# Linear attention in two interleaved pairs: the norms and the two-layer network of one pair ahead of the other pair's attention parts

## The chip, the cores and the metric

The program runs on one core of one Trainium2 chip. All data is float32. The number looked at is the device time of one execution in microseconds (us); the kernel before takes 1393.8 us (median of 3 runs, 1392.89 to 1394.4). One execution was also profiled: every instruction of every engine has a start and a duration in its trace. TensorE (PE) multiplies, VectorE (DVE) and ScalarE (ACT) work elementwise, GpSimd (POOL) does some elementwise work and gathers, SyncE (SP) issues transfers. Each engine works through its own list of instructions; the lists are tied together by semaphores.

## The reference, cut to what matters

An audio tower: a gated attention layer, softmax attention with a mixture of experts, then four layers of linear attention, then a second mixture of experts. The change is in the four linear-attention layers. Each of them computes, for 8 sequences of 371 frames (worked on as 376 frames x 8 positions in 8 lanes, 128 channels):

```python
Q = (src @ Wq + bq).reshape(s, b, NHEAD, dk)
K = (src @ Wk + bk).reshape(s, b, NHEAD, dk)
V = (src @ Wv + bv).reshape(s, b, NHEAD, dk)
phiQ = jax.nn.elu(Q) + 1.0
phiK = jax.nn.elu(K) + 1.0
context = jnp.einsum('sbhd,sbhe->bhde', phiK, V)
out = jnp.einsum('sbhd,bhde->sbhe', phiQ, context)
denom = jnp.einsum('sbhd,bhd->sbh', phiQ, phiK.sum(0))
attn = (out / (denom[..., None] + EPS_ATTN)).reshape(s, b, d)
out = _layernorm(src + attn @ Wo + bo, g1, be1)
ffn = jax.nn.relu(out @ W1 + bf1) @ W2 + bf2
return _layernorm(out + ffn, g2, be2)
```

In the tower the attention runs over the 8 sequences of one frame (the kernel's SEQ), so the frames are independent of each other, and the kernel may cut them into lanes as it likes.

## The kernel before, in words

The frames are cut into 8 lanes of 47 frames x 8 sequences = 376 columns. Four lanes are in work at a time (a group g, two groups in all), as two pairs: pair 0 is lanes 0 and 1, pair 1 is lanes 2 and 3. A lane owns two banks of PSUM and its own buffers in SBUF. A task t is one layer of one pair: pair p = t % 2, layer t // 2 % 4, group t // 8. There are 16 tasks.

A task has two halves. `attention(t)` has the parts

- project: matmuls with Wk and Wq; ACT takes the exponentials (L1499); DVE makes phi of both (L2083, L2087) and the sums of the keys (L2091); POOL multiplies queries by these sums (L676) and masks the keys of the odd heads (L679)
- values: matmuls with Wv; DVE adds the bias (L2102). For the even tasks DVE also folds a mean into the layer's weights here (L2107, L2109, L2111)
- sums: the denominators, one matmul per lane that needs POOL's L676; ACT makes the reciprocal (L1505, L1508)
- scores0, scores1: 48 matmuls of 64x64 for lane 0 and lane 1 of the pair. Each fills all four banks of the pair, and DVE then masks it into SBUF (L2119, twice per lane). scores1 must wait until lane 0's mask has read the banks
- outputs: 96 small matmuls (L1122) on what both masks left, so it must wait for lane 1's mask; DVE multiplies by the reciprocal (L2129)

and `rest(t)` has the parts

- wo: L1218 and L1219, the residual and the output projection; ACT squares the result (L1467)
- var0: the mean of squares; ACT takes logarithm and exponential (L1471, L1473); DVE applies the norm (L2137) and its gain (L2140)
- up0, up1: the first layer of the network; ACT takes the relu (L1524)
- down: the second layer with the residual (L1240, L1243); ACT squares (L1467)
- var1: as var0; its L2140 gives the x of the pair's next layer.

A matmul of float32 is two records in the trace, so "x8" of project is 4 matmuls. L713 is the line of a helper that most of PE's matmuls share; the shapes tell them apart (128x376 with `lay` are project, up0 and up1; 128x376 with `cst` are var0, var1 and sums; 128x128 are values; 16x64 are the scores).

The generator `lane_parts()` gives the order, and PE, ACT and DVE all walk through the same one, each emitting its own instructions of every part. From the second task on, step t places attention(t) of one pair among rest(t-1) of the other pair: a[0] to a[5] are project, values, sums, scores0, scores1, outputs, and b[0] to b[5] are wo, var0, up0, up1, down, var1. All steps start with a[0], b[0]; the order of the other ten is the line L467. Step 8 (the change of group) and the last one have orders of their own and don't use L467, so it is used by 14 steps: t = 1 to 7 and 9 to 15. Step t = 9 has in addition the choice of experts after b[0], step 10 a placement. POOL walks only over the tasks (`key_products`); SP loads the weights of each layer when the layer two before has ended.

Of the kernel before, what the change touches and what calls it, by code (L numbers as in the profile page):

```python
# [149 lines left out]
def audio_tower(nc, cst_d, xcol_d, gat_d, smx_d, w1_d, b1_d, w2_d, b2_d, lay_d, gate1_d, wa_d, wb_d, wc_d, out_d):  # L150
# [11 lines left out]
    with ExitStack() as ctx:  # L162
# [244 lines left out]
        def task(t):  # L407

            return t % 2, t // 2 % LAYERS, t // 2 // LAYERS
# [13 lines left out]
        def attention(t):  # L423
            return [("project", t), ("values", t), ("sums", t), ("scores0", t), ("scores1", t), ("outputs", t)]

        def rest(t):
            return [("wo", t), ("var0", t), ("up0", t), ("up1", t), ("down", t), ("var1", t)]

        def enter(g, p):
            return [("in_center", (g, p)), ("in_var", (g, p))]  # L430

        def leave(g, p):
            return [("out_center", (g, p)), ("out_var", (g, p)), ("out_turn", (g, p))]
# [7 lines left out]
        def lane_parts():  # L441

            yield from enter(0, 0)
            yield from attention(0)[:1] + enter(0, 1) + attention(0)[1:]
            for t in range(1, TASKS + 1):
                p, layer, g = task(t)
                if t < TASKS and layer == 0 and g > 0:
                    if p == 0:
                        a = rest(t - 1)
                        b = leave(g - 1, 0) + enter(g, 0)  # L450
                        yield from (a[0], b[0], a[1], b[1], a[2], a[3], b[2], a[4], b[3], a[5], b[4])
                        a, b = attention(t), leave(g - 1, 1) + enter(g, 1)
                        yield from (a[0], b[0], a[1], b[1], a[2], b[2], a[3], b[3], a[4], b[4], a[5])
                        continue
                a = attention(t) if t < TASKS else []
                b = rest(t - 1)
                if not a:
                    c = leave(g - 1, 0)
                    yield from (b[0], c[0], b[1], c[1], b[2], b[3], c[2], b[4], b[5])
                    yield from leave(g - 1, 1)  # L460
                    continue
                yield from (a[0], b[0])
                if layer == 0 and g > 0:
                    yield "gate_exp", g - 1
                if layer == 1 and p == 0 and g > 0:
                    yield "place", g - 1
                yield from (a[1], b[1], a[2], b[2], b[3], a[3], b[4], a[4], b[5], a[5])  # L467

        def by_seq(ap):
            return ap.rearrange("p (t s) -> p s t", s=SEQ)  # L470
# [237 lines left out]
        def _(pe):  # L708
# [403 lines left out]
            def lane_outputs(t, i):  # L1112
# [12 lines left out]
                last.then_inc(sem("lin_pv"), 1)  # L1125

            for what, at in lane_parts():
                if what in ("in_center", "out_center"):
                    g, p = at
# [124 lines left out]
        def _(act):  # L1254
# [214 lines left out]
            def rstd(name, l, b, count):  # L1469
# [3 lines left out]
                go(l_buf(l, "r1")[:, 0:NT], l_buf(l, "r1")[:, 0:NT], ACT.Exp, scale=-0.5).then_inc(sem(name + "_rstd"), 1)  # L1473

            for what, at in lane_parts():
                if what in ("in_center", "out_center", "in_var", "out_var"):
                    g, p = at
# [55 lines left out]
        def _(dve):  # L1533
# [493 lines left out]
            pending = iter(())  # L2027

            for what, at in lane_parts():
                if what == "in_center":  # L2030
                    pass
# [187 lines left out]
```

## Time and profile before

| | before |
|---|---|
| time, median of 3 | 1393.8 us |
| time of the profiled execution | 1391.77 us |
| its span, first to last instruction | 1389.8 us |
| PE busy | 1171.0 us, 84% |
| DVE busy | 791.5 us, 57% |
| ACT busy | 653.5 us, 47% |
| POOL busy | 294.1 us, 21% |
| mean granted clock of TensorE | 0.918 |
| stretch of the linear attention | about 696 to 1150 us |

The busy time counts work alone. A row of the timeline is one or several like instructions that follow each other on an engine: start, duration, engine, line, operation, output and input, count, and in brackets how long the engine stood idle before, and whose work ended that wait. "issue" means that nothing in the profile explains the wait. The granted clock is 1.00 at 2.4 GHz and 0.50 at 1.2 GHz.

### The profile page before, as it was taken

What the parts mean: (1) busy time and instruction counts of PE and PEld (TensorE: products, weight loads), DVE (VectorE), ACT (ScalarE), POOL (GpSimd) and SP (SyncE); (2) the same over time, 40 slices, a digit from 0 to 9 for tenths busy, and PEclk for the clock granted to TensorE, in tenths of its full rate; (3) what the DMA queues carried; (4) which work ended last, traced back from release to release, by engine and by line L of the source; (5) the groups of instructions that cost most, each with busy time, mean ns of one, the idle gap of its engine ahead of it and who ended that gap; (6) DMA issues with size and microseconds to landing.
All of it is one profiled execution on the core that took longest, in us unless ns stands there. A gap on an engine that the chain in (4) does not pass through costs nothing.

```text
span 1389.8 us, 33123 instructions
## 1 busy us (share of the span) xinstructions
PE 1171.0 (84%) x13172; PEld 813.1 (59%) x13173; DVE 791.5 (57%) x1627; ACT 653.5 (47%) x1079; POOL 294.1 (21%) x329
## 2 busy tenths in 40 slices
PE   6697987879999998878688899978899885999982
PEld 3454544545555555767355555545555554999981
DVE  3786868565666642535556566466756644444445
ACT  3454544434555445544334545444444543555540
POOL 1202112002121240141511212011222413304206
PEclk9899999889999987989689999989999996999995
DMA  7000000031000000121500000000001001212212
GB/s 271 18 1 1 0 1 0 1 120 18 2 2 2 2 22 25 47 84 47 204 3 20 2 20 20 1 19 2 19 14 32 15 11 44 71 45 72 64 38 90
DMA packets 42030, 51.02 MB, mean 37 GB/s; under 512 B 8464, under 2 KB 36112, under 8 KB 40624
## 3 DMA queue, kind: packets, MB, share of 16 engines
q1 hardware_dynamic: 37296, 39.77, 8.7%
q0 software_dynamic: 4608, 9.45, 2.3%
q8 instruction: 95, 1.56, 0.5%
q14 instruction: 31, 0.25, 0.1%
HBM read 31.93 MB, written 17.27 MB: 35 GB/s over the span
## 4 chain that ended last, share of the span: by engine, by line
PE 65%; DVE 17%; ACT 7%; issue 5%; POOL 4%; DMA 2%; DVEq 0%; ACTq 0%; SPq 0%; POOLq 0%
PE ps L713 35%; PE ps L1070 6%; PE ps L1243 3%; PE ps L1122 3%; DVE big L2119 2%; POOL big L637 2%; PE ps L791 2%; PE ps L781 2%; ACT big L1281 2%; PE ps L1240 2%; PE ps L987 2%; PE ps L984 2%; PE ps L970 1%; PE ps L998 1%; DVE big L2140 1%
## 5 line engine op out<-in xcount | busy, mean ns | idle before, releaser
L713 PE MATMUL ps<-big 16*64 16x64 f32 (+6 forms) x5616 | 328.0, 286 | 38.6 <-ACT big L1436 12.3
L713 PEld LDWEIGHTS ps<-big 16*64 16x64 f32 (+4 forms) x5616 | 271.6, 160 | 108.2 <-issue 48.5
L713 PE MATMUL ps<-big,cst 128*128 128x376 f32 (+3 forms) x400 | 160.7, 526 | 52.1 <-ACT big L1369 21.9
L713 PEld LDWEIGHTS ps<-big,cst 128*128 128x128 f32 x400 | 73.3, 205 | 111.0 <-ACT big L1369 31.2
L1281 ACT ACTIVATE big<-ps 128x744 f32<-128x744 f32 (+1 forms) x96 | 75.6, 788 | 91.0 <-PE ps L713 90.0
L1568 DVE TENSOR_REDUCE big<-ps 128x2 f32<-128x742 f32 (+1 forms) x96 | 88.6, 928 | 49.3 <-PE ps L713 37.1
L1070 PE MATMUL ps<-big 128*128 x832 | 113.0, 279 | 3.2 <-DVE big L1923 1.4
L2119 DVE TENSOR_TENSOR big<-ps,cst 128x768 f32<-128x768 f32 x64 | 58.3, 953 | 97.1 <-PE ps L713 97.1
L713 PE MATMUL ps<-big,lay 128*128 128x376 f32 x256 | 102.4, 537 | 12.9 <-DVE big L2140 7.7
L1436 ACT ACTIVATE big<-big 128x1024 f32 (+1 forms) x104 | 92.7, 892 | 39.6 <-PE ps L713 26.2
L637 POOL DMA_INDIRECT big<-slot_y,slot_no x72 | 68.1, 945 | 194.6 <-DMA slot_y<-big 173.9
L1070 PEld LDWEIGHTS ps<-big 128*128 128x128 f32 x832 | 102.2, 194 | 5.4 <-issue 4.3
L627 POOL DMA_INDIRECT slot_x<-big,slot_no x72 | 69.5, 966 | 138.2 <-DVE tile_expert L1860 117.7
L676 POOL TENSOR_TENSOR big<-big 128x376 f32<-128x376 f32 x32 | 26.5, 827 | 338.0 <-DVE big L2091 338.0
L1912 DVE COPY big<-ps 128x128 f32<-128x128 f32 x102 | 29.3, 287 | 104.7 <-PE ps L1042 103.2
L649 POOL TENSOR_TENSOR big<-big 128x744 f32<-128x744 f32 x28 | 42.0, 1501 | 207.6 <-ACT big L1281 207.6
L713 PEld LDWEIGHTS ps<-big,lay 128*128 128x128 f32 x256 | 48.9, 206 | 59.0 <-DVE big L2140 27.9
L1467 ACT ACTIVATE big<-ps,lay_shift 128x376 f32<-128x376 f32 x64 | 36.8, 575 | 96.9 <-PE ps L1243 66.6
L603 POOL TENSOR_TENSOR big<-big,cst 128x371 f32<-128x371 f32 x32 | 37.1, 1189 | 205.5 <-ACT big L1369 205.5
L1471 ACT ACTIVATE big<-ps,cst 128x376 f32<-128x376 f32 x80 | 45.3, 566 | 50.8 <-PE ps L713 50.2
L1499 ACT ACTIVATE big<-ps,lay 128x376 f32<-128x376 f32 x64 | 36.8, 575 | 64.9 <-PE ps L713 62.5
L1452 ACT ACTIVATE big<-ps 128x512 f32<-128x512 f32 x64 | 38.2, 597 | 46.9 <-PE ps L713 46.9
(227 smaller groups left out, 1981.9 us busy)
## 6 DMA issues: line engine op xcount, KB each, us to landing
big<-slot_x SPq DMA_DIRECT2D x26, 256.0 KB
slot_y<-big SPq DMA_DIRECT2D x26, 256.0 KB
lay<-in_lay SPq DMA_DIRECT2D x8, 581.0 KB, 3.8
slot_x<-h_all SPq DMA_DIRECT2D x4, 1024.0 KB, 13.2
big<-in_w SPq DMA_DIRECT2D x2, 2048.0 KB, 10.7
big<-in_xcol SPq DMA_DIRECT2D x8, 289.8 KB
big<-in_wa SPq DMA_DIRECT2D x1, 2048.0 KB, 7.8
big<-in_wb SPq DMA_DIRECT2D x1, 2048.0 KB, 12.2
```

The source lines that it names most:

```text
L627: pool.indirect_dma_start(out=slot_x[0:n_tiles * P, :], out_offset=by_slot(slot_no[:, column:column + 1]), in_=rows[:, j, :], in_offset=No ...
L637: pool.indirect_dma_start(out=fetched[:, q, :], out_offset=None, in_=slot_y[0:n_tiles * P, :], in_offset=by_slot(slot_no[:, at:at + 1]))\
L649: nc.gpsimd.tensor_tensor(s_buf("ex2", u % 3, 2).rearrange("p (r q) -> p r q", r=STRIPS), both[:, :, 0, :], both[:, :, 1, :], ALU.add).the ...
L713: return mm(out, w, x, start=True, stop=True)
L1070: last = mm(ps[7][:, 0:P], hid[:, u, f * P:(f + 1) * P], ffn[1 + stage][:, bass.ds(e, 1), f * P:(f + 1) * P].rearrange("p e f -> p (e f)") ...
L1122: last = mm(bank1(l, b)[r * ROW:(r + 1) * ROW, j * H:(j + 1) * H], l_buf(l, "vz")[block_rows, v:v + ROW], l_buf(l, "sm")[block_rows, a:a + H],
L1243: last = mm(bank1(l, 0)[:, 0:NT], CL.of(w, "w2")[:, f * P:(f + 1) * P], l_buf(l, f"e{f}")[:, 0:NT], start=False, stop=(f == 1))
L1281: go(ex_of(u, 2 * h, 2 * h + 2)[0:m, :].rearrange("p (r c) -> p r c", r=2), psum[0:m, 4 * 512:6 * 512].rearrange("p (r c) -> p r c", r=2)[ ...
L1436: go(wup[:, k % 2 * 2:k % 2 * 2 + 1 + stage, :], weights[:, :, bass.ds(e, 1), :].rearrange("p i e f -> p i (e f)"), ACT.Copy).then_inc(sem ...
L1471: go(l_buf(l, "r1")[:, 0:NT], bank1(l, b)[:, 0:NT], ACT.Ln, bias=eps).then_inc(sem(name + "_rstd"), 1)
L1568: nc.vector.tensor_reduce(spare, banks[:, :, 0:T], AX_X, ALU.max, negate=True).then_inc(sem("maxes"), 1)
L2119: last = tt(l_buf(l, "sm").rearrange("p (r x q) -> p r x q", r=4, q=HALF)[:, 2 * half:2 * half + 2], strips[:, 2 * half:2 * half + 2, 0:TP ...
```

## The change: one line of the order

```diff
@@ -464,7 +464,7 @@
                     yield "gate_exp", g - 1
                 if layer == 1 and p == 0 and g > 0:
                     yield "place", g - 1
-                yield from (a[1], b[1], a[2], b[2], b[3], a[3], b[4], a[4], b[5], a[5])
+                yield from (b[1], a[1], b[2], b[3], a[2], b[4], a[3], b[5], a[4], a[5])
```

By name, a step was: project, wo, values, var0, sums, up0, up1, scores0, down, scores1, var1, outputs. It is now: project, wo, var0, values, up0, up1, sums, down, scores0, var1, scores1, outputs. Nothing is added or taken away, no semaphore is changed, and the lists of PE, ACT and DVE move together.

PE, one step from wo's last matmul to the next project. `ps` is PSUM, `big` the large SBUF buffer, `lay` the layer's weights, `cst` constants. Before:

```order
L713 MATMUL ps<-lay,big 128x128 x6
L713 MATMUL ps<-big,cst 128x376 x4
L713 MATMUL ps<-big,lay 128x376 x4
L713 MATMUL ps<-big 64x64 x48
L1240 MATMUL ps<-big,cst 128x376
L1243 MATMUL ps<-big,lay 128x376 x2
L1240 MATMUL ps<-big,cst 128x376
L1243 MATMUL ps<-big,lay 128x376 x2
L713 MATMUL ps<-big 64x64 x48
L713 MATMUL ps<-big,cst 128x376 x2
L1122 MATMUL ps<-big 32x64 x96
```

The same stretch of PE's list now:

```order
L713 MATMUL ps<-big,cst 128x376 x2
L713 MATMUL ps<-lay,big 128x128 x6
L713 MATMUL ps<-big,lay 128x376 x4
L713 MATMUL ps<-big,cst 128x376 x2
L1240 MATMUL ps<-big,cst 128x376
L1243 MATMUL ps<-big,lay 128x376 x2
L1240 MATMUL ps<-big,cst 128x376
L1243 MATMUL ps<-big,lay 128x376 x2
L713 MATMUL ps<-big 64x64 x48
L713 MATMUL ps<-big,cst 128x376 x2
L713 MATMUL ps<-big 64x64 x48
L1122 MATMUL ps<-big 32x64 x96
```

The two matmuls of var0 now stand ahead of the values, the two of sums behind up0 and up1, and down (L1240, L1243) ahead of the first scores. var1's two matmuls stand between the two scores, and the second scores directly ahead of the outputs.

DVE, an odd step, from the key sums to the product with the reciprocal. L2102 is the values' bias, L2137 and L2140 are a norm, L2119 is the mask, L2129 belongs to outputs. Before:

```order
L2091 TENSOR_REDUCE big<-big 128x47 x2
L2102 TENSOR_TENSOR big<-ps,lay 128x12x16 x4
L2137 SCALAR_TENSOR_TENSOR big<-ps,lay_shift,big 128x376
L2140 TENSOR_SCALAR big<-big,lay 128x376
L2137 SCALAR_TENSOR_TENSOR big<-ps,lay_shift,big 128x376
L2140 TENSOR_SCALAR big<-big,lay 128x376
L2119 TENSOR_TENSOR big<-ps,cst 128x768 x4
L2137 SCALAR_TENSOR_TENSOR big<-ps,lay_shift,big 128x376
L2140 TENSOR_SCALAR big<-big,lay 128x376
L2137 SCALAR_TENSOR_TENSOR big<-ps,lay_shift,big 128x376
L2140 TENSOR_SCALAR big<-big,lay 128x376
L2129 TENSOR_TENSOR big<-ps,big 128x2x3x64 x2
```

The same stretch of DVE's list now:

```order
L2137 SCALAR_TENSOR_TENSOR big<-ps,lay_shift,big 128x376
L2140 TENSOR_SCALAR big<-big,lay 128x376
L2137 SCALAR_TENSOR_TENSOR big<-ps,lay_shift,big 128x376
L2140 TENSOR_SCALAR big<-big,lay 128x376
L2102 TENSOR_TENSOR big<-ps,lay 128x12x16 x4
L2119 TENSOR_TENSOR big<-ps,cst 128x768 x2
L2137 SCALAR_TENSOR_TENSOR big<-ps,lay_shift,big 128x376
L2140 TENSOR_SCALAR big<-big,lay 128x376
L2137 SCALAR_TENSOR_TENSOR big<-ps,lay_shift,big 128x376
L2140 TENSOR_SCALAR big<-big,lay 128x376
L2119 TENSOR_TENSOR big<-ps,cst 128x768 x2
L2129 TENSOR_TENSOR big<-ps,big 128x2x3x64 x2
```

The norm of var0 moved ahead of the values' bias (and so, in an even step, ahead of the three fold instructions behind it). The norm of var1, four instructions, moved from behind both masks to between them.

## Rows read from the trace of the kernel before

**Rows 1.** Waits, 696 to 1150 us: total us, times, longest.
```profile
PE ps L1122 <- issue: 16.0, 8, 2.4
...
PE ps L1122 <- DVE big L2119: 8.8, 16, 1.9
...
PE ps L713 <- POOL big L676: 7.8, 12, 1.1
PE ps L713 <- DVE big L2140: 7.7, 10, 1.7
```
**Rows 2.** The same stretch: busy us of PE, PEld, DVE, ACT, POOL; clock; DMA.
```profile
696.00:1150.00 454.00, 394.25 (x7123) 248.16 (x7114) 274.20 (x519) 219.71 (x413) 86.98 (x84) 0.95 0.05 14
```
**Rows 3.** Timeline of step 3, odd: start us, duration us.
```profile
758.24 2.79 PE L713 MATMUL ps<-big,lay 128*128 128x376 f32 x8
...
763.40 1.50 PE L713 MATMUL ps<-lay,big 128*128 128x128 f32 x12
763.60 0.57 ACT L1467 ACTIVATE big<-ps,lay_shift 128x376 f32<-128x376 f32 x1 [0.63 <-PE ps L1219]
763.82 0.99 DVE L2091 TENSOR_REDUCE big<-big 128x47 f32<-128x376 f32 x2
...
764.74 2.06 PE L713 MATMUL ps<-big,cst 128*128 128x376 f32 x6
765.57 0.57 ACT L1471 ACTIVATE big<-ps,cst 128x376 f32<-128x376 f32 x1 [1.40 <-PE ps L713]
...
766.73 0.61 DVE L2137 SCALAR_TENSOR_TENSOR big<-ps,lay_shift,big 128x376 f32<-128x376 f32 x1 [0.87 <-ACT big L1473]
...
768.17 3.19 PE L713 MATMUL ps<-big,lay 128*128 128x376 f32 x8
...
768.67 0.47 DVE L2140 TENSOR_SCALAR big<-big,lay 128x376 f32<-128x376 f32 x1
...
771.29 1.25 PE L713 MATMUL ps<-big 16*64 16x64 f32 x96
772.48 0.90 PE L1240 MATMUL ps<-big,cst 128*128 128x376 f32 x2
...
776.47 1.26 PE L713 MATMUL ps<-big 16*64 16x64 f32 x96
...
777.65 1.53 PE L713 MATMUL ps<-big,cst 128*128 128x376 f32 x4
777.76 1.82 DVE L2119 TENSOR_TENSOR big<-ps,cst 128x768 f32<-128x768 f32 x2 [3.35 <-PE ps L713]
...
779.64 1.65 PE L1122 MATMUL ps<-big 64*32 64x64 f32 x143 [0.46 <-DVE big L2119]
779.75 0.61 DVE L2137 SCALAR_TENSOR_TENSOR big<-ps,lay_shift,big 128x376 f32<-128x376 f32 x1 [0.16 <-ACT big L1473]
...
781.81 0.55 DVE L2129 TENSOR_TENSOR big<-ps,big 128x384 f32<-128x384 f32 x1
```
**Rows 4.** Timeline of PE, step 4, even.
```profile
783.77 2.79 PE L713 MATMUL ps<-big,lay 128*128 128x376 f32 x8
...
797.79 1.25 PE L713 MATMUL ps<-big 16*64 16x64 f32 x96
...
806.13 2.11 PE L1122 MATMUL ps<-big 64*32 64x64 f32 x192 [0.45 <-DVE big L2119]
```
**Rows 5.** Timeline of PE, the first task, with no rest beside it.
```profile
702.06 2.93 PE L1122 MATMUL ps<-big 64*32 64x64 f32 x192 [1.92 <-DVE big L2119]
```
**Rows 6.** Timeline of PE: project behind two other gaps in the outputs.
```profile
732.67 3.96 PE L713 MATMUL ps<-big,lay 128*128 128x376 f32 x8
...
833.71 4.49 PE L713 MATMUL ps<-big,lay 128*128 128x376 f32 x8
```
**Rows 7.** Windows around one gap: columns as in rows 2.
```profile
730.00:732.00 2.00, 0.33 (x25) 0.33 (x32) 0.38 (x1) 0.00 (x0) 0.00 (x0) 0.91 0.00 0
732.00:734.00 2.00, 2.00 (x49) 1.33 (x31) 0.56 (x1) 0.00 (x0) 0.00 (x0) 0.50 0.03 8
```

## The prediction

> **What bounds the kernel now.** The waits of the linear-attention stretch come first. PE stands in it for 16.0 us in gaps called "issue" within the outputs (8 of 16), 8.8 us for DVE's mask ahead of the outputs, 7.8 us for POOL's key product ahead of sums, and 7.7 us for DVE's norm ahead of up0 [rows 1]. The windows then show how little is left: PE is busy 394 of 454 us, DVE 274, ACT 220 [rows 2]. So PE's list sets the pace, and a step costs its matmuls plus PE's waits. The reader is to see in the timeline of an odd step where these lie: from project (758.24) to scores0 (771.29) pass 13.05 us, the head; from scores0 to the outputs (779.64) 8.35 us, the tail, of which PE waits 0.46 [rows 3]. An even step has a head of 14.02 us (783.77 to 797.79) and a tail of 8.34 [rows 4]; its DVE also folds the weights ahead of var0's norm.
>
> **The step laid out anew.** The same durations, in the new order, from the start of project at 0, clock full.
>
> Head. Project and wo end at 5.16 (763.40, rows 3). var0 of lane 0 follows at once: its square is ready, as lane 1's, one later, starts at 763.60. That one ends at 764.17, so var0 of lane 1 starts at 6.0, after a wait of 0.2; a matmul of 376 columns costs 0.63 (the 4 of project and the 4 of wo in 5.16). The values take another 1.3 and end at 7.9. ACT starts 0.83 after var0 does (764.74 to 765.57), and DVE's L2137 follows 1.16 later (766.73): the norm of lane 0 starts at 7.15. DVE is free by then (L2091 ends at 764.81, that is 6.57). The four norm instructions take 766.73 to 769.14, 2.41, and the first network matmul may go 1.44 after their start (768.17) [rows 3]. So up0 of lane 0 starts at 8.6, after a wait of 0.7, and up0 of lane 1 at 9.6, after 0.4; up1 ends at 11.5. sums no longer waits for POOL and ends at 12.77. ACT has the reciprocals to make behind the four relus, eight instructions of under 0.6, and is through by about 14.8, beside down. In the even step the fold stands behind the norm and the bias on DVE and ends near 12.7, with no one waiting. The new head is 12.77 for both kinds: 0.28 us less for an odd step, 1.25 less for an even one.
>
> Tail. down takes 3.99 (772.48 to 776.47), scores0 1.19 (771.29 to 772.48) [rows 3]: scores0 now runs from 16.76 to 17.95. The mask starts 0.11 later (777.65 to 777.76) and takes 1.82: 18.06 to 19.88. var1 occupies PE until 19.2 only, so scores1, which needs the banks back, waits 0.7 and runs from 19.94 to 21.12. DVE does not go on to its mask. var1's norm stands first in its list; its input is ready at 17.95 + 0.83 + 1.16 = 19.95, just behind the first mask, and the four instructions take 779.75 to 781.81, 2.07 [rows 3]. The second mask runs from 22.02 to 23.84, and the outputs start at 23.90. PE has nothing between 21.12 and 23.90: a wait of 2.78 where before var1 filled all but 0.46. The new tail is 11.13, which is 2.78 more.
>
> Each odd step thus grows by 2.50 us and each even one by 1.53. Of the 14 steps that use the line 8 are odd: 8 x 2.50 + 6 x 1.53 = 29.2 us.
>
> What is moved but costs nothing: x of the next layer is ready earlier (norm at 22.0 instead of behind both masks), but the next project doesn't wait for it now either. SP's weight load is triggered by that x and starts earlier, beside the outputs; its first reader is more than a step away. POOL's queue is as it was. The experts' choice and placement in steps 9 to 11 put two small DVE instructions behind each part; those behind var1 now stand ahead of a mask on the path, an estimated 1 us in all (six of some 0.2), which I leave inside the range.
>
> **The clock.** A gap of about 2 us is enough to halve PE's clock here: the window behind the gap of step 1 shows 0.50, the one of the gap 0.91 [rows 7]. Project then takes 3.96 or 4.49 for 2.79 [rows 6, 4]. That is 1.2 and 1.7 more, 1.4 in the mean; it happened behind five of the eight gaps, of which the rows show the first and the worst. The new wait of 2.78 is longer than any of these gaps (2.4 at most, rows 1). The fall comes some 2 us into it and so catches the outputs: at half clock they took 2.93 instead of 2.11 [rows 5, 4], 0.8, with about 0.1 of project behind them, 0.9. In the 7 steps that keep their "issue" gap a second 1.4 follows in project. That is 14 x 0.9 + 7 x 1.4 = 22.4; before it was 5 x 1.4 = 7. The difference is 15; some steps will escape, so I take 13. Its bounds: nothing more than now (0), and both outputs and project at half clock in every step (outputs 0.8 and project 1.4 in 14 steps, less 7: 24).
>
> **Sum.** 29.2 + 13 = 42 us on the profiled execution's 1391.8 (its span and 2.0 around it): 1434. The median of the runs lies 2.0 above that execution, so 1436. The terms not seen in a row are the waits of the new order; from below, the wait ahead of the outputs can't be under the 1.92 that the first task shows, where a mask alone stands between scores1 and outputs [rows 5].
>
> Whether the norm really holds up the second mask hangs on the order in which DVE serves its list. The Trainium skill (TensorE: Matmul & The Clock Gate, on the array's architecture and the engine queues) says that VectorE and ScalarE take their instructions strictly first in, first out, and that only TensorE pulls weight loads ahead. By that rule the tail is the 11.13 above; could DVE take the ready mask first, the outputs would start at 23.11, and the sum would be 11 us less. No row before tells the two apart, since there the norm was always the later one.
>
> **Rivals.**
> - The clock gives nothing more: five dips before, about as many after. For it: three of the eight gaps left the clock alone (project took 2.79 behind the one of step 3, rows 4). Against: 2.78 is longer and stands close behind another wait of 0.7. Time: 1393.8 + 29.2 = 1423.
> - The "issue" gaps vanish because PE's supply of instructions catches up in the new wait. They lie in every second step at the same place, two thirds into the outputs (record 143 of 192, rows 3), so they go by position in the list, and that position does not move. For it: the wait is right ahead. Against: the gap comes 1.65 us into the outputs, after some 280 instructions, so what is missing was asked for within them. Seven gaps of 2.0 and their half-clock projects gone: 14 for the gaps and 9.8 x 0.9 for the dips, 1436 - 14 - 9 = 1413.
> - The waits of the head grow as well: the low clock lasts through project and wo, and POOL's work beside DVE stretches the norm. The upper bound of the clock term, 24, and 0.5 us per step more: 1393.8 + 29.2 + 24 + 7 = 1454.
> - Not slower: the supply is what counts. If the wait lets the supply run ahead for the whole of the next step, the 16.0 us of gaps and the 7 of their dips go (23), which leaves 6.2 of the 29.2; it ends below zero once the head gives 0.5 us more per step than laid out, of the 1.3 that it still holds in waits (0.2, 0.7 and 0.4). With all of them gone, 1393.8 + 6.2 - 18 = 1382. Against it speaks the position of the gaps, and that no dip at all may come from a wait of 2.8 us.
>
> On the second of these: the gap of step 3 begins 1.65 us after the outputs do, with 143 of 192 records done (rows 3). The Trainium skill (Runtime: NRT & Kernel Launch, Instruction fetch mechanics) says that an engine's instructions come in blocks of 256 and that the next block is fetched while the current one runs, mostly hidden. By that rule a stretch of waiting ahead of a dense one should give the fetch its time, the gaps would go, and the time would be that rival's 1413; the trace shows that in the densest stretch a fetch isn't hidden, which is why I leave it at a small chance.
>
> **How the numbers follow.** Forecast of 1436: 0.58. Clock unchanged, 1423: 0.18. Supply gaps gone, 1413: 0.08. Heavier, 1454: 0.11. Not slower, 1382: 0.03; 0.02 for what I don't see. Two runs of this kernel can be told apart from about 0.2%, 2.8 us. The range from 1415 to 1452 leaves out some 0.15 to 0.2. Slower 0.95, within 0.2% 0.02, faster 0.03.
>
> **What would show it.** Right: in the profile after, L1122 waits for DVE's L2119 ahead of nearly every outputs, some 2.8 us each, 35 to 42 us in all instead of 8.8, and PE's second scores for L2119 some 0.7; DVE's L2137 stands between the two masks; the waits for POOL's L676 at sums are gone; head about 12.8 us, tail about 11.1; the "issue" gaps are still there in every second step; the granted clock of the stretch falls from 0.95 to about 0.92. Wrong: a wait ahead of the outputs near 1.9 (the norm then doesn't hold the mask), issue gaps gone, a head over 13.5 (the network's start is not where I put it), or a clock as before. A time under 1410 or over 1455 would mean that the layout of the step itself is wrong.

## The result: 3.8% slower, and the profile after

The changed kernel takes 1445.8 us (median of 4 runs, 1443.67 to 1447.28) against 1393.35 us for the kernel before in the same comparison: ratio 1.0379, 95% interval 1.0357 to 1.0401. The forecast was 1436 us, in a range of 1415 to 1452.

The profiled execution of the changed kernel took 1443.67 us, its span is 1441.7 us, 51.9 more than before. The waits of PE in its linear attention, read as rows 1 (this window, 696 to 1210 us, holds the whole stretch, which has become longer):

```profile
PE ps L1122 <- DVE big L2119: 40.4, 16, 2.7
...
PE ps L1122 <- issue: 15.3, 8, 2.3
...
PE ps L713 <- DVE big L2119: 10.2, 16, 2.0
...
PE ps L713 <- DVE big L2140: 9.0, 14, 4.1
```

The wait of the outputs (L1122) for the mask (L2119) was 8.8 us in 16 tasks [rows 1] and is 40.4 us. The second scores now wait for the first mask: 10.2 us. The wait for POOL's L676 ahead of sums, 7.8 us before, is no longer among the waits. The wait for a norm ahead of up0 grew from 7.7 to 9.0, and its longest is 4.1. The gaps called "issue" in the outputs are the 8 they were, 15.3 us for 16.0.

Step 3 of the changed kernel, from project to the outputs, in the columns of rows 3:

```profile
764.64 3.83 PE L713 MATMUL ps<-big,lay 128*128 128x376 f32 x8
...
770.83 1.73 PE L713 MATMUL ps<-big,cst 128*128 128x376 f32 x4
...
772.40 1.50 PE L713 MATMUL ps<-lay,big 128*128 128x128 f32 x12
...
774.24 3.19 PE L713 MATMUL ps<-big,lay 128*128 128x376 f32 x8 [0.34 <-DVE big L2140]
...
777.27 1.42 PE L713 MATMUL ps<-big,cst 128*128 128x376 f32 x4
...
778.53 0.79 PE L1240 MATMUL ps<-big,cst 128*128 128x376 f32 x2
...
782.42 1.25 PE L713 MATMUL ps<-big 16*64 16x64 f32 x96
...
783.60 1.53 PE L713 MATMUL ps<-big,cst 128*128 128x376 f32 x4
783.71 1.82 DVE L2119 TENSOR_TENSOR big<-ps,cst 128x768 f32<-128x768 f32 x2 [7.44 <-PE ps L713]
...
785.67 1.24 PE L713 MATMUL ps<-big 16*64 16x64 f32 x96 [0.55 <-DVE big L2119]
785.69 0.61 DVE L2137 SCALAR_TENSOR_TENSOR big<-ps,lay_shift,big 128x376 f32<-128x376 f32 x1 [0.16 <-ACT big L1473]
...
787.76 1.82 DVE L2119 TENSOR_TENSOR big<-ps,cst 128x768 f32<-128x768 f32 x2
...
789.63 1.89 PE L1122 MATMUL ps<-big 64*32 64x64 f32 x143 [2.71 <-DVE big L2119]
```

The first mask ends at 785.53, DVE goes to the norm of var1 (785.69), although the second scores are done at 786.9, and begins the second mask only at 787.76. Two windows show the outputs behind it, with the clock third from last:

```profile
789.00:792.00 3.00, 1.89 (x143) 1.67 (x144) 1.13 (x2) 0.00 (x0) 0.00 (x0) 0.78 0.02 5
792.00:794.00 2.00, 0.86 (x49) 0.73 (x48) 0.00 (x0) 0.00 (x0) 0.00 (x0) 0.50 0.00 0
```

PE is idle to 789.63. Here the half clock does not come in that wait, but after it: the granted clock is 1.00 up to 789.6, and the 0.78 of the first window puts its fall at about 790.7, 1 us into the outputs. It then covers the rest of them and the project that follows.

```profile
786.90:789.60 2.70, 0.02 (x2) 0.00 (x0) 2.64 (x4) 0.00 (x0) 0.00 (x0) 1.00 0.00 0
```

The same holds where the outputs have no gap. Those of step 2 (762.21, 2.50 us) have none, and the project of step 3 behind them (764.64, above) still takes 3.83 for 2.79:

```profile
764.00:766.00 2.00, 2.00 (x52) 1.30 (x37) 0.56 (x1) 0.00 (x0) 0.00 (x0) 0.50 0.01 4
```

Over the stretch the granted clock is 0.89, in a window of 484 us that before had 0.94 (0.95 over the shorter one of rows 2).

**Where the 51.9 us lie.** The starts of the outputs cut the stretch into steps. Differences against before, in us: steps 1 to 7 give 1.9, 1.7, 4.0, 3.4, 4.6, 2.3, 4.6; step 9 gives 7.5; steps 10 to 15 give 3.1, 2.9, 2.8, 3.2, 2.7, 4.0. Together 48.4. Step 8, with its own order, gives 0.5, what lies behind the last outputs 0.5, and 2.5 were lost ahead of the stretch, where nothing was changed: this part varies by some us from one execution to the next (the first outputs start between 700.4 and 706.0 in the twelve profiles of this study). The experiments are therefore also compared by the time from the first to the last outputs, which one row per kernel shows. Before:

```profile
L1122 PE MATMUL ps<-big x3072: 212/217/315, 702.1 to 1122.5; 64*32 64x64 f32 x192
```

and after:

```profile
L1122 PE MATMUL ps<-big x3072: 212/308/315, 704.6 to 1174.3; 64*32 64x64 f32 x192
```

That is 420.4 us before, 469.7 us after, 49.3 more. The middle one of the three durations (median ns of one matmul record of the outputs) went from 217 to 308: most of the outputs now run at half clock.

### The profile page after: what moved, and what is told of

Same layout as the page of the kernel before. It is cut to its first block, busy times and chain, and to the rows that moved or that the text cites. A ratio compares the mean times of both kernels' runs of the same rounds, so it can differ in the third digit from the quotient of the medians.

```text
span 1441.7 us, 33123 instructions
## 1 busy us (share of the span) xinstructions
PE 1191.4 (83%) x13172; PEld 830.5 (58%) x13173; DVE 790.1 (55%) x1627; ACT 656.4 (46%) x1079; POOL 296.6 (21%) x329
## 4 chain that ended last, share of the span: by engine, by line
PE 66%; DVE 15%; ACT 8%; issue 5%; POOL 3%; DMA 2%; DVEq 0%; SPq 0%; ACTq 0%; POOLq 0%
PE ps L713 36%; PE ps L1070 6%; PE ps L1122 3%; PE ps L1243 3%; DVE big L2137 3%; DVE big L2119 2%; POOL big L637 2%; PE ps L791 2%; DVE big L2140 2%; PE ps L781 2%; ACT big L1281 2%; PE ps L1218 2%; PE ps L987 1%; PE ps L1219 1%; PE ps L984 1%
## 5 line engine op out<-in xcount | busy, mean ns | idle before, releaser
L713 PE MATMUL ps<-big,lay 128*128 128x376 f32 x256 | 114.2, 588 | 14.7 <-DVE big L2140 9.0
L1568 DVE TENSOR_REDUCE big<-ps 128x2 f32<-128x742 f32 (+1 forms) x96 | 88.6, 929 | 49.3 <-PE ps L713 37.1
L2119 DVE TENSOR_TENSOR big<-ps,cst 128x768 f32<-128x768 f32 x64 | 58.2, 952 | 100.3 <-PE ps L713 100.3
L676 POOL TENSOR_TENSOR big<-big 128x376 f32<-128x376 f32 x32 | 27.7, 866 | 382.2 <-DVE big L2091 382.2
L1122 PE MATMUL ps<-big 64*32 64x64 f32 x3072 | 44.8, 277 | 55.7 <-DVE big L2119 40.4
L713 PEld LDWEIGHTS ps<-big,lay 128*128 128x128 f32 x256 | 54.9, 232 | 61.4 <-DVE big L2140 24.7
L1122 PEld LDWEIGHTS ps<-big 64*32 64x32 f32 x3072 | 39.2, 128 | 60.2 <-DVE big L2119 43.1
```

The costliest lines, as they stand in the source:

```text
L713: return mm(out, w, x, start=True, stop=True)
L1122: last = mm(bank1(l, b)[r * ROW:(r + 1) * ROW, j * H:(j + 1) * H], l_buf(l, "vz")[block_rows, v:v + ROW], l_buf(l, "sm")[block_rows, a:a + H],
L1568: nc.vector.tensor_reduce(spare, banks[:, :, 0:T], AX_X, ALU.max, negate=True).then_inc(sem("maxes"), 1)
L2119: last = tt(l_buf(l, "sm").rearrange("p (r x q) -> p r x q", r=4, q=HALF)[:, 2 * half:2 * half + 2], strips[:, 2 * half:2 * half + 2, 0:TP ...
```

## The experiments

All times are medians of the runs of one comparison. Those of the kernel before were 1393.6 in the first comparison, 1394.3 in the second and 1393.7 in the third.

**The new head with the old tail.**

```diff
-                yield from (b[1], a[1], b[2], b[3], a[2], b[4], a[3], b[5], a[4], a[5])
+                yield from (b[1], a[1], b[2], b[3], a[2], a[3], b[4], a[4], b[5], a[5])
```

> The new head (var0, values, up0, up1, sums) with the old tail (scores0, down, scores1, var1, outputs). Theory (the loss sits in the tail): the head gives 0.28 us in 8 odd steps and 1.25 us in 6 even ones, 9.7 us, and step 9, where VectorE is late with the choice of experts, gives some 3.5 us back: 1387 us, wait of the outputs for the mask 0.46 each as before. Rival (the network moved ahead is itself what costs, by VectorE being later with the norm than with the values): 1400 us or more.

Measured 1410.2 us, ratio 1.0118 (1.0092 to 1.0144); first to last outputs 436.2 us, 15.8 more than before. By the number the rival seems to hold. The trace says something else:

```profile
776.49 1.24 PE L713 MATMUL ps<-big 16*64 16x64 f32 x96 [1.14 <-ACT big L1505]
```

This is scores0, and it waits 1.14 us for ScalarE's L1505. Waits of this kind add up to 16.7 us (15 of them, one of which, 0.8 us, the kernel before has too). The cut itself made this wait: without down between them, scores0 comes straight behind sums, and the reciprocal's first half, which must have read the bank, is queued on ACT behind four relus. From project (762.33) to the end of sums (775.35) it is 13.0 us here, where the sum said 12.77. The expectation missed in step 9 too: it does not get its time back with the old tail, but takes 36.6 us where the kernel before takes 30.3. So this run doesn't measure the head; it shows what down hides in the changed kernel. The head was measured again below.

**The old head with the new tail.**

```diff
-                yield from (b[1], a[1], b[2], b[3], a[2], b[4], a[3], b[5], a[4], a[5])
+                yield from (a[1], b[1], a[2], b[2], b[3], b[4], a[3], b[5], a[4], a[5])
```

> The old head with the new tail (down, scores0, var1, scores1, outputs). Theory: 14 steps x 2.78 us and 13 to 14 us of half clock: 1393 + 39 + 13 = 1445 us, about the time of the changed kernel, plus what its head gave and minus what its step 9 lost. Rival (the tail costs little by itself, the two together do): under 1425 us.

Measured 1445.7 us, ratio 1.0383 (1.0351 to 1.0415), the time of the whole change, as expected.

```profile
L1122 PE MATMUL ps<-big x3072: 212/310/313, 701.1 to 1175.8; 64*32 64x64 f32 x192
```

474.7 us, 54.3 more than before and 5.0 more than the changed kernel. The tail alone makes the loss. Between the two profiles the new head takes 5 us back from it: 8.7 us in the 13 steps other than 8 and 9, against a loss of 3.3 in step 9 (37.8 for 34.5). The medians of the two kernels do not tell them apart.

**The second mask ahead of var1's norm, on DVE alone.**

```diff
-        def lane_parts():
+        def lane_parts(masks_first=False):
...
-                yield from (b[1], a[1], b[2], b[3], a[2], b[4], a[3], b[5], a[4], a[5])
+                yield from (b[1], a[1], b[2], b[3], a[2], b[4], a[3]) + ((a[4], b[5]) if masks_first else (b[5], a[4])) + (a[5],)
...
-            for what, at in lane_parts():
+            for what, at in lane_parts(True):
```

> The changed kernel, but VectorE's list alone has the second mask ahead of var1's norm; TensorE's and ScalarE's lists are those of the changed kernel. Theory (the norm between the masks holds the outputs up): the wait ahead of the outputs falls from 2.71 to about 1.95 us, 14 x 0.79 = 11 us less, and a few us more from fewer stretches at half clock: 1430 to 1435 us. Rival (the second mask waits for TensorE only, and the norm is hidden): 1446 us as the changed kernel.

Measured 1421.9 us, ratio 1.0195 (1.0165 to 1.0225); first to last outputs 452.3 us, 17.4 less than the changed kernel. DVE and PE in step 3:

```profile
782.34 1.82 DVE L2119 TENSOR_TENSOR big<-ps,cst 128x768 f32<-128x768 f32 x2 [1.43 <-PE ps L713]
784.08 0.60 DVE L2137 SCALAR_TENSOR_TENSOR big<-ps,lay_shift,big 128x376 f32<-128x376 f32 x1
784.22 2.19 PE L1122 MATMUL ps<-big 64*32 64x64 f32 x143 [1.92 <-DVE big L2119]
```

The wait ahead of the outputs is 1.92, the value of rows 5, where nothing but a mask stands there either; the norm follows the mask and delays no one. The norm's place thus costs 0.79 us a step, 11 us. Of the other 6, 2.2 are shorter supply gaps (13.1 for 15.3). The rest, about 4, is put down to the clock behind a shorter wait; no run shows that by itself. The median fell by 24, to 8 us below the expected range; the single profile does not show why by so much. DVE does take its list in the written order: in the changed kernel the second scores were done at 786.9 and their mask began at 787.76, behind the norm. By the rule of strict first in, first out for ACT and DVE that the Trainium skill gives (TensorE: Matmul & The Clock Gate, section "Architectural detail: the array is 16× 32×32, not 1× 128×128") this is what had to happen, and the trace agrees.

**The wait filled with matmuls that nothing reads.**

```diff
                 elif what == "outputs":
+                    if t not in (0, 2 * LAYERS):
+                        pe.wait_ge(sem("n78_rstd"), 2 * norm4(t - 1, 1, 0) - 1)
+                        for _ in range(10):
+                            project(ps[4 * (1 - p) + 1][:, TP:512], K("ident"), K("ident"))
                     pe.wait_ge(sem("lin_masked"), t2(t, 1))
```

> The changed kernel with 10 matmuls of 128 columns, 2.1 us at full clock, into unused columns ahead of the outputs in the 14 steps, inside the wait of 2.71 us. They add work that nothing reads. Theory (14 us of the loss are half clock that this wait brings): the waits end when they did, the clock stays up, 1446 - 14 = 1432 us or a little less; the gaps called issue may lie elsewhere, since the list is longer. Rival (the clock costs little, the loss is the waits alone): 1446 us or, with the added matmuls on the path, up to 1450.

Measured 1427.6 us, ratio 1.0216 (1.0176 to 1.0256); first to last outputs 454.9 us, 14.8 less than the changed kernel, though it does 140 more matmuls. One step of it:

```profile
785.08 1.27 PE L713 MATMUL ps<-big 16*64 16x64 f32 x96 [0.55 <-DVE big L2123]
786.28 2.50 PE L713 MATMUL ps<-cst 128*128 128x128 f32 x20
789.03 2.18 PE L1122 MATMUL ps<-big 64*32 64x64 f32 x192 [0.26 <-DVE big L2123]
791.14 2.80 PE L713 MATMUL ps<-big,lay 128*128 128x376 f32 x8
```

The outputs start as long after the second scores as in the changed kernel (3.95 against 3.96 us), but take 2.1 us, and project 2.8. The granted clock of the window from 696 to 1180 us is 0.95, for 0.89 in the changed kernel. So the waits cost some 15 us through the clock, where 13 had been put into the sum, but the figure is rough. The longer list has 10 gaps with 17.8 us in place of 8 with 15.3, which hides 2.5 us of gain. And 4.1 us of the 14.8 lie in step 8, which has no filled wait in it and takes between 50.0 and 54.2 us in the twelve profiles. In the 13 steps other than 8 and 9 the gain is 8.9 us, about 12 once their 3.3 us of added gaps are allowed for.

**The changed kernel with the old order in step 9.**

```diff
-                yield from (b[1], a[1], b[2], b[3], a[2], b[4], a[3], b[5], a[4], a[5])
+                if layer == 0 and g > 0:
+                    yield from (a[1], b[1], a[2], b[2], b[3], a[3], b[4], a[4], b[5], a[5])
+                else:
+                    yield from (b[1], a[1], b[2], b[3], a[2], b[4], a[3], b[5], a[4], a[5])
```

> The changed kernel with the old order in step 9 alone, where VectorE is late with the choice of experts. Theory: that step goes back from 37.8 us to 30.3 us between the starts of the outputs, 7.5 us: 1438 us. Rival (the delay only moves on to the next step): 1443 us or more.

Measured 1438.2 us, ratio 1.0311 (1.0273 to 1.0349), as expected. In the profiles the step shrinks from 37.8 to 32.1 us (960.46 to 992.60), and the stretch from 469.7 to 464.2. The 1.8 us that are left over the 30.3 of before are in the main a project at half clock, 4.49 for 2.79, behind the gap of step 8's outputs. The changed kernel has the same slow project (964.05). What happens in step 9 of the changed kernel:

```profile
971.81 0.17 DVE L2007 TENSOR_SCALAR big<-big 128x12 f32<-128x12 f32 x1 [6.72 <-ACT big L1487]
...
978.01 0.59 DVE L2137 SCALAR_TENSOR_TENSOR big<-ps,lay_shift,big 128x376 f32<-128x376 f32 x1
...
979.72 5.44 PE L713 MATMUL ps<-big,lay 128*128 128x376 f32 x8 [4.09 <-DVE big L2140]
```

DVE stands 6.72 us at the choice of experts until ACT's exponential of the gate comes; all its work on project starts after that. Before, DVE was late as well (5.0 us at the same line), but PE had the values, var0 and sums to do in the meantime. Now up0 comes right after the values and needs the norm, which DVE reaches only at 978.01: PE stands 4.09 us, and up0 and up1 then run mostly at half clock, 5.44 for 3.19.

**The early norm with the old tail, step 9 as before.** The diff is against the kernel before.

```diff
-                yield from (a[1], b[1], a[2], b[2], b[3], a[3], b[4], a[4], b[5], a[5])
+                if layer == 0 and g > 0:
+                    yield from (a[1], b[1], a[2], b[2], b[3], a[3], b[4], a[4], b[5], a[5])
+                else:
+                    yield from (b[1], a[1], b[2], a[2], b[3], a[3], b[4], a[4], b[5], a[5])
```

> The kernel before with this order in 13 steps, step 9 left as it was: project, wo, var0, values, up0, sums, up1, scores0, down, scores1, var1, outputs. The norm of var0 is early as in the changed kernel, the tail is the old one, and up1 stands between sums and scores0, so that ScalarE's reciprocal has time (in the run with the new head and the old tail scores0 waited 1.1 us for it in each step). Theory: the head's 0.28 us in 7 odd steps and 1.25 us in 6 even ones, 9.5 us, are free of charge: 1384 us. Rival (the early norm has a price of its own): 1394 us or more.

Measured 1386.8 us, ratio 0.9948 (0.9927 to 0.9969); first to last outputs 412.2 us, 8.2 less than before. The early norm has no price of its own, but it is worth less than the 9.5 us of the sum: 2.7 of the 8.2 lie in step 8, whose order is that of before, and the 13 steps together give 5.8. At full clock, from project to scores0, an odd step gains 0.1 us (12.95 in step 3 for 13.05) and an even one about 1.2 (12.98 in step 14 for 14.15).

**The fold of the weights later on DVE.**

```diff
                             last.then_inc(sem("lv"), 1)
+                    elif what == "sums":
                         if p == 0:
```

> The kernel before with VectorE's fold of the weights (L2107, L2109, L2111) moved from the values to the part sums, that is behind var0's norm; nothing else is moved. Theory: the head of the 6 even steps was 0.97 us longer for the fold alone: 5.8 us less, 1388 us, and the even heads become 13.05 us. Rival (the even head is longer for GpSimd or the transfers): 1393 us.

Measured 1389.1 us, ratio 0.9963 (0.9944 to 0.9982), as expected. The head of step 4 is 13.06 us (780.76 to 793.82) for 14.02 before [rows 4]:

```profile
780.76 2.79 PE L713 MATMUL ps<-big,lay 128*128 128x376 f32 x8
...
790.70 3.20 PE L713 MATMUL ps<-big,lay 128*128 128x376 f32 x8
793.82 1.25 PE L713 MATMUL ps<-big 16*64 16x64 f32 x96
```

So 0.96 of the 1.25 us that the sum gives the early norm in an even step have nothing to do with the network's place: it is the fold that stood ahead of the norm.

**Lane 1's outputs behind the next project.**

```diff
+        def split(t):
+            return 0 <= t < TASKS - 1 and t not in (2 * LAYERS - 1, 2 * LAYERS)
...
-                yield from (a[0], b[0])
+                yield from (a[0],) + ((("outputs1", t - 1),) if split(t - 1) else ()) + (b[0],)
...
-                    for i in range(2):
+                    for i in range(1 if split(t) else 2):
                         lane_outputs(t, i)
+                elif what == "outputs1":
+                    lane_outputs(t, 1)
...
                                     ALU.min, ALU.add).then_inc(sem("phi"), 1)
+                            if i == 0 and split(t - 1):
+                                heads_of(t - 1, 1)
```

`heads_of(t, i)` is DVE's product with the reciprocal (L2129) for one lane, put into a function.

> The kernel before with lane 1's 48 matmuls of the outputs issued behind the next task's project in 13 steps (VectorE's product for lane 1 goes between its work on the two lanes of that project). Theory: the gaps called issue come because more than 256 records of TensorE's list lie in 2 us of outputs; with project between, they fall from 16.0 us to under 5, and the stretches at half clock with them: 1375 to 1382 us. Rival (the gaps don't depend on how dense the list is): as many gaps, and the split costs or gains nothing: 1393 us.

Measured 1377.9 us, ratio 0.988 (0.9851 to 0.9909), as expected. The gaps in the outputs fall from 8 to 3:

```profile
PE ps L1125 <- issue: 4.9, 3, 2.5
```

The two full ones, 2.15 and 2.52 us, stand in the outputs of tasks 7 and 8, which this kernel leaves whole; the third, in the last task (also whole), is 0.21.

**The list shifted by 48 records.**

```diff
+            for _ in range(12):
+                project(ps[7][:, 0:P], K("ident"), K("ident"))
             project(ps[7][:, 0:2 * LAYERS], K("center"), lay_b[:, :]).then_inc(sem("shift_sum"), 1)
```

> The kernel before with 12 matmuls that nothing reads (48 records) once, at the start of the linear attention; every later instruction of TensorE stands 48 records further on in its list. Theory (the gaps go by position in the list, in blocks of 256 records): they come 24 matmul records earlier in the outputs, behind about record 119 instead of 143, as many and as long; 1394 to 1397 us. Rival (they go by what the step does at that moment, such as a mask or a transfer): they stay behind record 143.

Measured 1392.6 us, ratio 1.0007 (0.9985 to 1.0029).

```profile
731.46 1.40 PE L1124 MATMUL ps<-big 64*32 64x64 f32 x118 [0.45 <-DVE big L2121]
733.16 0.99 PE L1124 MATMUL ps<-big 64*32 64x64 f32 x74 [0.31 <-issue]
756.44 2.03 PE L1124 MATMUL ps<-big 64*32 64x64 f32 x182 [0.45 <-DVE big L2121]
760.97 0.32 PE L1124 MATMUL ps<-big 64*32 64x64 f32 x10 [2.50 <-issue]
```

The gap of step 1 moved from behind record 142 to behind record 118, 24 matmul records earlier, which is what 12 matmuls are: the place in the list decides. But "as many and as long" was wrong. That gap shrank to 0.31 us, and a new one of 2.50 us stands at record 182 of step 2, which had none. In all there are 10 gaps with 17.0 us; the eight long ones now stand behind records 180 to 185, none of them in a task that had one before. Counting blocks of 256 records (128 of the matmul kind) explains both. A gap is full when the block boundary ahead of it lies inside the outputs too. In step 1 the shift moved the earlier boundary out of the outputs, into the wait and the parts ahead of them; in step 2 the shift brought a second boundary in, at 182 behind one at 54.

That these gaps are waits for instructions can be read from the DMA part of the profile, which has a queue for them. Before, over the whole span (transfers, MB, share of 16 engines):

```profile
q8 instruction: 95, 1.56, 0.5%
```

That is 16.4 KB each. From 696 to 1150 us it makes 57 transfers, while PE and PEld have 14237 records [rows 2], 250 to a transfer; and the kernel with the filled waits, whose list is 560 records longer, has 97 transfers for 95. In step 1 one starts at 728.7, 1.1 us into the outputs, and takes 1.4; PE goes on at 731.67, behind a gap of 2.38, 1.5 us after it has landed. In step 3 one starts at 780.7 and takes 0.9; PE goes on at 783.11, again 1.5 after. In the twelve profiles every gap called "issue" in the outputs, short or long, ends 1.2 to 1.6 us after such a transfer has landed. With the list shifted, that of step 1 starts at 730.8, ahead of the outputs (731.46), and the gap is short; that of step 2 starts at 758.1, 1.7 us into them, and the gap is 2.50.

**Both faster versions together.** The alternating order and the split outputs, against the kernel with the split.

```diff
-                yield from (a[1], b[1], a[2], b[2], b[3], a[3], b[4], a[4], b[5], a[5])
+                if layer == 0 and g > 0:
+                    yield from (a[1], b[1], a[2], b[2], b[3], a[3], b[4], a[4], b[5], a[5])
+                else:
+                    yield from (b[1], a[1], b[2], a[2], b[3], a[3], b[4], a[4], b[5], a[5])
```

> The two changes that were faster put together: the alternating order of the ten parts in 13 steps and lane 1's outputs behind the next project. They act at different places (the head; the supply in the outputs). If they add, 1394 x 0.9948 x 0.988 = 1370 us; if the split already took what the early norm gives (with it the head of the even steps waits 1.1 us for the norm), between 1372 and 1378 us.

Measured 1379.1 us, ratio 0.9914 (0.989 to 0.9938), not told apart from the split alone. The two gains do not add; the second of the two expectations is the nearer one, missed by 1 us. In step 2 the up0 of both lanes has a wait for the norm again (0.64 and 0.42 us); what in the combination brings it back was not tested. The split outputs with the old order, 1377.9 us, is the fastest version of this study.

## Why the prediction was right, and where it missed

**The tail was right.** Down to outputs was laid out as 11.13 us; the trace has 11.10 (778.53 to 789.63). The wait of 2.78 ahead of the outputs is 2.71, the one of 0.7 ahead of scores1 is 0.55. That the norm between the masks holds the outputs was the disputed step, and the run with the masks first settles it.

**The head was right at full clock.** 12.77 us was said; where the clock stays up it is 12.86 to 12.91 (in the two runs with the masks first and with the filled wait), 14.0 in step 10, which has the placement of the experts in it. In the changed kernel itself it is 13.5 to 14.3 in the steps other than 9 and 10, 13.89 in step 3. That is at or over the 13.5 that the prediction called a sign of being wrong, and yet the network starts where it was put: project takes 3.83 us instead of 2.79. The sum had not given project that loss in the steps without a supply gap. The worth of the head in the 13 steps other than 9, 9.5 us by the sum, came out as 8.7 between the run with the new tail alone and the whole change.

**Step 9 was missed.** Of the experts' work in steps 9 to 11 the text said that it costs an estimated 1 us, from the small instructions behind each part. It overlooked the wait at the head of that work. Step 9 was counted at 2.5 us like every odd step, and grew by 7.5. The step that failed is "DVE is free by then": it was read from step 3 and does not hold in the ninth, where DVE has just stood 6.72 us. The wait of 5.0 us of the kernel before at the same place was there to read. The norm that comes late makes 3.3 of the 5.0 us that were missed there; 1.7 are the project at half clock behind step 8's gap. Together the 5.0 are half of the 10 us between the profiled execution (1443.7) and its forecast (1434); 3.5 more lie outside the 14 steps.

**The clock was right in size, but not in when it falls.** 13 us were put in. The 13 other steps grew by 40.9 us, of which the layout has 26.7 (7 x 2.50 and 6 x 1.53), so 14.2 are left for the clock; the filled wait gives about 12 for the same steps. The mean clock of the stretch was put at 0.92 and is 0.89. The text let the fall come "some 2 us into" the wait, catch the outputs whole (0.8 us) and 0.1 of project, 0.9 in all, and gave project 1.4 only in the steps with a supply gap, 2.3 in all. The traces have the fall inside the wait, 1.2 us into it, in steps 4 and 6 alone (outputs 2.92 us). In the other 12 steps the clock is 1.00 through the wait and falls 0.1 to 1.4 us into the outputs. So a part of the outputs goes free, and the project behind them is slow each time, in steps 2 to 7 and 10 to 15: a step without a gap loses 1.3 to 2.0 us to the clock instead of 0.9, one with a gap about 1.7 to 2.0 instead of 2.3. These errors nearly cancel, and that the sum of the clock comes out so near is in part luck.

**The rivals.** The clock as before (1423) fell by the windows. The supply catching up in the new wait (1413) fell as well: 8 gaps and 15.3 us remain, at the same records. The reason given, that the missing instructions were asked for inside the outputs, is what the transfers show: in step 3 of the changed kernel one starts at 790.7, 1.1 us into the outputs, and PE goes on 1.3 us after it has landed. The Trainium skill (Runtime: NRT & Kernel Launch, Instruction fetch mechanics) has blocks of 256 instructions, the next one fetched while one runs, "mostly hidden". The trace agrees on the 256 within what it records, 250. In the outputs, where 256 records pass in 1.4 us (384 in 2.11, rows 4), the fetch is not hidden. The heavier case (1454) had one thing right, that the low clock lasts through project in every step, but not the 24 us at which it priced the clock. The one that was not slower (1382) did not come.

## What to carry to other kernels

When several engines walk one list of parts, look at the two parts that end up side by side on the engine that sets the pace: if the second needs what another engine makes of the first, that engine's time stands open unless a third part lies between them. Moving a part changes what stands ahead of it in every engine's row; here a norm of 2.07 us in the wrong place on DVE cost more than all the head could give. And the waits of 2.7 us on TensorE were paid twice here, since part of what followed them ran at half clock.

## What the runs showed of the hardware that was not expected

- TensorE's supply of instructions has its own places. The long gaps in the outputs (1.7 to 2.4 us before) come where two boundaries of 256 records lie within one run of small matmuls. A shift of the list by 48 records moves the boundaries by 24 matmul records, and with them the long gaps into other steps. Putting project, 2.8 us of larger matmuls, into the middle of the run removed 11 us of gaps and made the kernel 1.2% faster.
- The half clock can come late. In 12 of the 14 steps the granted clock was 1.00 through the wait of 2.71 us and fell 0.1 to 1.4 us after TensorE was at work again. The project behind the outputs that had waited was slow each time, in step 3 with 3.83 us for 2.79.
- Matmuls that nothing reads, put into a wait, made the changed kernel 15 to 18 us faster (15 in the one profile, 18 between the medians). The gaps did not become shorter; the granted clock of the stretch rose from 0.89 to 0.95.
